# A transformer block on images: the expert stage in joint halves, its stores in runs of four tokens

**Trace summary.** One profiled execution on the slowest core, in us unless ns is written; L12 is line 12 of the kernel. 1 busy time (PEld: TensorE's weight loads), 2 busy tenths in 40 slices (PEclk: granted clock), 3 DMA queues, 4 the chain that ended last, 5 costly groups with the idle time before them and its releaser, 6 DMA issues.

```text
span 3333.7 us, 66302 instructions
## 1 busy us (share of the span) xinstructions
PE 2945.1 (88%) x23401; PEld 1256.6 (38%) x23401; DVE 2471.2 (74%) x3210; ACT 2199.2 (66%) x3825; POOL 619.7 (19%) x497
## 2 busy tenths in 40 slices
PE   3788888888878899999999999999999999999775
PEld 2444444444434233333333333333333333333354
DVE  6788888888856878778778778778777777787342
ACT  2477777677665477767767767777777776777520
POOL 0344444444430001101001001001001011011100
PEclk6899999999998899999999999999999999999876
DMA  3000000000008110110100100101101101100022
GB/s 84 6 15 14 14 14 14 14 14 14 14 16 317 37 21 1 21 21 1 21 18 4 21 10 12 21 2 21 21 2 20 21 2 21 21 1 1 7 39 39
DMA packets 130450, 81.57 MB, mean 24 GB/s; under 512 B 111284, under 2 KB 120085, under 8 KB 129173
## 3 DMA queue, kind: packets, MB, share of 16 engines
q1 hardware_dynamic: 128629, 78.26, 9.5%
q10 hardware_dynamic: 1568, 0.04, 0.0%
HBM read 39.57 MB, written 32.11 MB: 22 GB/s over the span
## 4 chain that ended last, share of the span: by engine, by line
PE 62%; issue 12%; DVE 11%; POOL 6%; ACT 6%; DMA 2%; ACTq 1%; POOLq 0%; SPq 0%; DVEq 0%
PE ps L1531 19%; PE ps L1508 16%; PE ps L1478 15%; DVE arena L1117 5%; POOL arena L512 3%; PE ps L1541 2%; POOL arena L518 2%; ACT arena L667 1%; PE ps L1358 1%; ACT L693 1%; DMA arena<-in_x 1%; POOL arena L528 1%; DVE arena L958 1%; DVE arena L964 1%; PE ps L1590 1%
## 5 line engine op out<-in xcount | busy, mean ns | idle before, releaser
L1117 DVE TENSOR_REDUCE arena<-ps 128x2 f32<-128x896 f32 (+1 forms) x1408 | 1483.5, 1082 | 429.5 <-PE ps L1478 415.6
L800 ACT ACTIVATE arena<-ps 128x512 f32<-128x512 f32 (+1 forms) x2464 | 1375.7, 595 | 519.0 <-PE ps L1508 506.8
L1508 PE MATMUL ps<-arena 97*128 97x512 f16 (+1 forms) x2800 | 894.5, 360 | 24.4 <-issue 19.8
L1478 PE MATMUL ps<-arena 96*128 96x448 f16 x2800 | 774.5, 359 | 35.9 <-DVE arena L1117 27.0
L1531 PE MATMUL ps<-arena 128*32 128x512 f32 (+1 forms) x6176 | 684.6, 521 | 17.6 <-DVE arena L1139 17.0
L1508 PEld LDWEIGHTS ps<-arena 97*128 97x128 f16 (+1 forms) x2800 | 254.4, 100 | 704.3 <-ACT arena L800 504.7
L1478 PEld LDWEIGHTS ps<-arena 96*128 96x128 f16 x2800 | 255.1, 99 | 326.4 <-DVE arena L1117 110.9
L577 POOL TENSOR_TENSOR tok<-arena,tok 128x128 f32 (+3 forms) x112 | 47.8, 427 | 1564.1 <-DVE arena L1139 1564.1
L518 POOL TENSOR_TENSOR arena<-arena 113x784 f32<-113x784 f32 x128 | 192.4, 1503 | 429.4 <-DVE arena L967 429.4
L1531 PEld LDWEIGHTS ps<-arena 128*32 128x32 f32 x6176 | 132.1, 111 | 254.2 <-ACT arena L800 144.2
L512 POOL TENSOR_TENSOR arena<-arena 113x784 f32<-113x784 f32 x128 | 192.2, 1502 | 130.6 <-DVE arena L958 130.6
(11 more groups left out here) (180 smaller groups left out, 2788.2 us busy)
## 6 DMA issues: line engine op xcount, KB each, us to landing
arena<-qk_scratch SPq DMA_DIRECT2D x96, 196.0 KB, 4.1
qk_scratch<-arena SPq DMA_DIRECT2D x16, 448.0 KB, 5.1
arena<-ximg SPq DMA_DIRECT2D x16, 400.0 KB, 7.0
arena<-in_x SPq DMA_DIRECT2D x4, 1568.0 KB, 8.3
xa_scratch<-arena SPq DMA_DIRECT2D x32, 196.0 KB, 1.9
res_scratch<-arena SPq DMA_DIRECT2D x32, 196.0 KB, 2.1
arena<-xa_scratch SPq DMA_DIRECT2D x4, 1568.0 KB, 8.2
arena<-res_scratch SPq DMA_DIRECT2D x4, 1568.0 KB, 11.8
```

The lines of the kernel that those rows point to most:

```text
L800: act.activation(pk[0:rows, x % DEPTH, QC * m:QC * m + n], ps[0:rows, w % SB, 0:n], ACT.Exp, scale=float(C) ** -0.5).then_inc(att["exp"], 1)
L1117: dve.tensor_reduce(mxp[0:rows, p, 2 * u:2 * u + k], ps[0:rows, at_:at_ + k, 0:KN], AX_X, ALU.max)\
L1478: last = pe.matmul(ps[0:rows, MB + 2 * (j % 2) + n % 2, 0:KN], q2[p][0:96, T * t:T * t + rows], k2[p][0:96, KN * m:KN * m + KN], start=Tru ...
L1508: last = pe.matmul(ps[0:rows, bank, at_ % QC:at_ % QC + chunk_cols(c)], k2[p][0:97, T * t:T * t + rows], q2[p][0:97, QC * c:QC * c + chunk ...
```

**Old kernel.**

| what | before |
|---|---|
| median of three runs | 3336.25 us |
| the profiled execution's own time | 3335.47 us |
| its span | 3333.7 us |
| PE, DVE, ACT, POOL busy, share of the span | 88%, 74%, 66%, 19% |
| mean granted TensorE clock | 0.949 |
| from the end of TensorE's attention work to the end of the span | 205 us |
| wait of the first expert transposes for the last image's normalisation | 12.6 us |
| a copy of 512 columns, ScalarE and VectorE, expert stage | 597 ns, 691 ns |
| ScalarE's pass over 3136 columns (L834) | 2.9 us |
| stores of the result | 50688 packets, 6.42 MB |

**Computes.**

```python
def _L1_ffn_ref(x, gate_w, gate_b, weight1, weight2):
    logits = jnp.einsum('bsd,ed->bse', x, gate_w) + gate_b
    probs = jax.nn.softmax(logits, axis=1)              # over the tokens
    vals, idx = jax.lax.top_k(probs.transpose(0, 2, 1), K)
    ...
    pooled = jnp.einsum('bked,bke->bed', gathered, topv)
    h = jnp.concatenate([pooled.transpose(1, 0, 2), ones], axis=-1)
    h = jax.nn.gelu(jnp.einsum('ebd,edh->ebh', h, weight1), approximate=False)
    h = jnp.concatenate([h, ones], axis=-1)
    out = jnp.einsum('ebh,eho->ebo', h, weight2)
    ...
    outputs = outputs.at[jnp.arange(Bn)[:, None], flat_idx].add(weighted)
...
t = t + _L1_attn_ref(_ln_t(t), ...)
t = t + _L1_ffn_ref(_ln_t(t), ...)
```

**Patch.** The expert stage now runs joint parts for both halves: the half of slots 8 to 15 first, then that of slots 0 to 7, for token columns and logits; then, half by half, the transposed weights and the pooled tokens; then hidden layer and output once for all 16 images; then both scatters. Each engine's order is written out for it. The pooling's products are 32 wide, one for each image and tile, where they were 128 wide for four images. The last image's normalisation goes from GpSimd to VectorE but for its power. Expert weights are loaded ahead of the attention's second image. Tokens stand in `tok` in another order, so that four tokens that follow each other in memory are on one partition, and a store writes them as one run of 512 bytes, after every four scattered tiles and for up to eight images at once; for that, ScalarE's copy of the attention's sums (`ua`) reads PSUM with a stride of four, and the transposes of the residual and of the selection read strided columns.

```diff
+        def row_cols(t):
+            return slice(QC * (t // 4) + t % 4, QC * (t // 4) + QC, 4) if t < NT - 1 else slice(S - TL, S)
+        def in_order(v, n):
+            return v.rearrange("p (i q) -> p q i", i=4) if n == QC else v
+        def as_rows(v, n):
+            return v.rearrange("p (q i) -> p q i", i=4) if n == QC else v
...
+        HALVES = (1, 0)
+        MH = S // 2
+        NP2 = -(-NT // 2)
+        def half_slot(o, b):
+            return PB * HALVES[o] + b
...
+            sp.dma_start(w1e, a["L1_ffn_weight1"].rearrange("e d h -> d e h")).then_inc(moe["weights"], 16)
+            sp.dma_start(w2e, a["L1_ffn_weight2"][:, 0:EH, :].rearrange("e h o -> h e o")).then_inc(moe["weights"], 16)
+            sp.dma_start(w2b, a["L1_ffn_weight2"][:, EH:EH + 1, :].rearrange("e h o -> (h o) e")).then_inc(moe["weights"], 16)
...
-            for h in range(B // PB):
-                sp.wait_ge(moe["add"], NT * (h + 1))
-                for k in range(PB * h, PB * (h + 1)):
-                    b = (k - 1) % B
-                    sp.dma_start(out_d[b, 0:(NT - 1) * T, :].rearrange("(t p) c -> p t c", p=T), tok[:, k, 0:NT - 1, :])\
-                      .then_inc(moe["stored"], 16)
-                    sp.dma_start(out_d[b, (NT - 1) * T:S, :], tok[0:TL, k, NT - 1, :]).then_inc(moe["stored"], 16)
-            sp.wait_ge(moe["stored"], 32 * B)
+            stores = [0]
+            def store(dst, src):
+                sp.dma_start(dst, src).then_inc(moe["stored"], 16)
+                stores[0] += 1
+            for o in range(2):
+                runs = [(PB - 1, PB, PB)] if HALVES[o] else [(B - 1, 0, 1), (0, 1, PB - 1)]
+                for c in range(NQ):
+                    sp.wait_ge(moe["add"], NP2 * o + min(2 * c + 2, NP2))
+                    for b, k, n in runs:
+                        if c < NQ - 1:
+                            store(out_d[b:b + n, QC * c:QC * (c + 1), :].rearrange("b (p i) c -> p b (i c)", i=4),
+                                  tok[:, k:k + n, 4 * c:4 * c + 4, :].rearrange("p b t c -> p b (t c)"))
+                        else:
+                            store(out_d[b:b + n, QC * c:S, :].rearrange("b p c -> p b c"), tok[0:TL, k:k + n, NT - 1, :])
+            sp.wait_ge(moe["stored"], 16 * stores[0])
...
-            center_slot(B)
-            normalize_slot(B)
+            pool.wait_ge(att["var"], B + 1)
+            pool.tensor_tensor(lnv[:, 4, :], lnv[:, 3, :], half[:, :], ALU.pow).then_inc(att["rstd"], 1)
...
-                act.activation(ua[:, 0:n], ps[:, AVB, 0:n], ACT.Copy).then_inc(att["acopy"], 1)
+                if n == QC:
+                    act.activation(ua[:, :].rearrange("p (i q) -> p i q", i=4),
+                                   ps[:, AVB, :].rearrange("p (q i) -> p i q", i=4), ACT.Copy).then_inc(att["acopy"], 1)
+                else:
+                    act.activation(ua[:, 0:n], ps[:, AVB, 0:n], ACT.Copy).then_inc(att["acopy"], 1)
...
+            def token_columns(o, n, gg):
+                f = o * NX + n
+                act.wait_ge(moe["xft"], 2 * f + gg + 1)
+                if f >= 3:
+                    act.wait_ge(moe["logit"], f - 2)
+                act.activation(as_rows(xft[:, f % 3, gg, 0:chunk_cols(n)], chunk_cols(n)),
+                               in_order(ps[:, 4 + 2 * (f % 2) + gg, 0:chunk_cols(n)], chunk_cols(n)), ACT.Copy)\
+                   .then_inc(moe[f"xftc{gg}"], 1)
+            def logits_copy(o, n):
+                f = o * NX + n
+                act.wait_ge(moe["logit"], f + 1)
+                act.activation(lg[o][:, QC * n:QC * n + chunk_cols(n)], ps[:, f % 3, 0:chunk_cols(n)], ACT.Identity,
+                               bias=gateb[:, 0:1]).then_inc(moe["logitc"], 1)
+            def token_exp(o):
+                act.wait_ge(moe["neg"], o + 1)
+                if o:
+                    act.wait_ge(moe["mk"], 2)
+                act.activation(pe_[:, :], lg[o][:, :], ACT.Exp, bias=st[:, o, 0:1], accum_out=st[:, o, 1:2])\
+                   .then_inc(moe["exp"], 1)
+            def token_scale(o):
+                act.wait_ge(moe["rsum"], o + 1)
+                for z in range(2):
+                    act.activation(pe_[:, MH * z:MH * z + MH], pe_[:, MH * z:MH * z + MH], ACT.Identity, scale=st[:, o, 2:3])\
+                       .then_inc(moe["scale"], 1)
+            def weights_copy(o):
+                for n in range(NX):
+                    k, rows = len(chunk_tiles(n)), tile_rows(4 * n)
+                    act.wait_ge(moe["mt"], NX * o + n + 1)
+                    if o and n == 0:
+                        act.wait_ge(moe["pool"], 1)
+                    act.activation(mt[0:rows, 4 * n:4 * n + k, :].rearrange("p t n -> p (t n)"), ps[0:rows, n % 4, 0:128 * k],
+                                   ACT.Copy).then_inc(moe["mtc"], 1)
+            def pooled_copy(o):
+                act.wait_ge(moe["pool"], o + 1)
+                for j in range(GB):
+                    last = act.activation(pooled[0:C, :, PB * o:PB * o + PB].rearrange("p e (g j) -> p j g e", j=GB)[:, j],
+                                          ps[C * j:C * j + C, 7, 0:2 * E].rearrange("p (g e) -> p g e", g=2), ACT.Copy)
+                last.then_inc(moe["poolc"], 1)
...
+            for n in range(NX):
+                token_columns(0, n, 0)
+                if n:
+                    logits_copy(0, n - 1)
+            logits_copy(0, NX - 1)
+            for n in range(NX):
+                if n == 1:
+                    token_exp(0)
+                if n == 5:
+                    token_scale(0)
+                token_columns(1, n, 0)
+                token_columns(1, n, 1)
+                if n:
+                    logits_copy(1, n - 1)
+            logits_copy(1, NX - 1)
+            weights_copy(0)
+            token_exp(1)
+            token_scale(1)
+            pooled_copy(0)
+            weights_copy(1)
+            pooled_copy(1)
+            expert_gelu()
...
+            def token_columns(n):
+                dve.wait_ge(moe["xft"], 2 * n + 2)
+                if n >= 3:
+                    dve.wait_ge(moe["logit"], n - 2)
+                dve.tensor_copy(as_rows(xft[:, n % 3, 1, 0:chunk_cols(n)], chunk_cols(n)),
+                                in_order(ps[:, 4 + 2 * (n % 2) + 1, 0:chunk_cols(n)], chunk_cols(n)))\
+                   .then_inc(moe["xftc1"], 1)
...
+            def top_tokens(o):
+                dve.wait_ge(moe["logitc"], NX * (o + 1))
+                dve.max(m8[:, o, :], lg[o][:, :]).then_inc(moe["top"], 1)
+                dve.wait_ge(moe["top"], o + 1)
+                dve.tensor_scalar(st[:, o, 0:1], m8[:, o, 0:1], -1.0, None, ALU.mult).then_inc(moe["neg"], 1)
+                dve.match_replace(mk[o][:, :], m8[:, o, :], lg[o][:, :], NEG).then_inc(moe["repl"], 1)
+                dve.wait_ge(moe["exp"], o + 1)
+                dve.reciprocal(st[:, o, 2:3], st[:, o, 1:2]).then_inc(moe["rsum"], 1)
+                dve.wait_ge(moe["repl"], o + 1)
+                for z in range(2):
+                    w = slice(MH * z, MH * z + MH)
+                    dve.wait_ge(moe["scale"], 2 * o + z + 1)
+                    dve.scalar_tensor_tensor(mk[o][:, w], mk[o][:, w], NEG, pe_[:, w], ALU.is_equal, ALU.mult)\
+                       .then_inc(moe["mk"], 1)
+            def expert_out():
+                dve.wait_ge(moe["out"], 1)
+                dve.wait_ge(moe["weights"], 48)
+                dve.tensor_tensor(eo[:, :].rearrange("p (b e) -> p b e", b=B),
+                                  ps[0:C, 5, 0:E * B].rearrange("p (e b) -> p b e", e=E),
+                                  w2b[:, :].rearrange("p (b e) -> p b e", b=1).broadcast_to([C, B, E]), ALU.add)\
+                   .then_inc(moe["outc"], 1)
...
+            def add_tiles(o, j):
+                k = half_slot(o, 0)
+                n, rows = min(2, NT - 2 * j), tile_rows(2 * j)
+                dve.wait_ge(moe["scat"], NP2 * o + j + 1)
+                v = tok[0:rows, k:k + PB, 2 * j:2 * j + n, :]
+                dve.tensor_tensor(v, v, ps[0:rows, (NP2 * o + j) % 4, 0:PB * C * n].rearrange("p (t b c) -> p b t c", b=PB, c=C), ALU.add)\
+                   .then_inc(moe["add"], 1)
+            token_columns(0)
+            dve.memset(pooled[C:C + 1, :, :], 1.0).then_inc(moe["ones"], 1)
+            token_columns(1)
             sum_slot(B)
             mean_slot(B)
+            token_columns(2)
+            center_last()
+            token_columns(3)
+            square_last()
+            token_columns(4)
             square_sum(B)
             variance_slot(B)
...
+            token_columns(5)
+            token_columns(6)
+            normalize_last()
+            top_tokens(0)
+            top_tokens(1)
+            expert_out()
+            for o in range(2):
+                for j in range(NP2):
+                    add_tiles(o, j)
...
+                    tokens_of(rgr[g % 2], g, n, 3, prep["rt"], row_cols)
...
+            def token_columns(o, n):
```

(123 more changed lines are left out.)

81 lines of the change are left out of this document (27 added, 54 removed).

**Forecast.** The serial 205 us expert tail after attention was the target; overlapped and joint stages would reach scatter's end at 3237 us and stores' end near 3247, 87 us less. Predicted 3250 us, range 3235 to 3273.

**Effect.** Run time went down by 2.8%.

| | before | changed |
|---|---|---|
| median | 3337.22 us (4 runs) | 3243.1 us (4 runs, 3240.7 to 3244.04) |
| ratio, 95% interval | | 0.9719 (0.9705 to 0.9732) |
| span of the profiled execution | 3333.7 us | 3242.5 us |
| end of TensorE's attention work | 3128.63 us | 3132.53 us |
| from there to the end of the span, the tail | 205.1 us | 110.0 us |

The kernel became 94 us faster. The tail became 95.1 us shorter, and the attention ended 3.9 us later, which makes the 91.2 us between the two spans. These 3.9 us are not put down to the change: in the eight profiles of this study the end of TensorE's attention work lies anywhere from 3125.8 to 3132.5 us, and five kernels whose attention has the same instructions as the changed kernel's fill that whole range.

What follows compares the result with a forecast made beforehand.

Steps and rivals of the forecast that it cites:

- Both selections of tokens hidden: Expert stage: selecting a half, four VectorE passes of about 14 us, runs beside the other half's logits and pooling.
- the old wait of 12.6: Start of expert stage: first half's token columns and logits fill most of the 12.6 us wait for the last image's normalisation.
- first half's logits done: Expert stage, new tail: the first half's logits run to about 3146 us.
- second half's logits done: Expert stage: second half's logits to 3166 us, ScalarE making three 0.6 us copies a chunk, exp and scaling between.
- first pooling done: Expert stage: weight transposes and copies to 3171 us, then the first half's pooling to 3181, no dearer than 11.8 us.
- second pooling done: Expert stage: the second half's transposes and pooling run to 3197 us.
- scatter begins: Expert stage: experts and blocks, run once for all images, are finished at 3210 us.
- scatter done: End of expert stage: the scatter stays 2 x 13.75 us of TensorE, to 3237 us.
- the 112 copies that the forecast called sorting: Attention: 112 sorting copies of 0.6 us each replace plain ones, and the attention itself should not move.
- the end of the stores: Final store beside the scatter: starts near 3212 us, 6.4 MB take 28 to 35 us with pauses, ending near 3247.
- about 13 us: Expert stage: hidden, output and transposes run once rather than twice, about 13 us less.
- The strongest way to a slower kernel: Attention loop: strided reads hold ScalarE, 0.9 us more each, 100 us come back, 3350 us; slower overall given 0.03.

**Why the prediction was right.**

The measured time is 3243.1 us and the forecast was 3250, in a range from 3235 to 3273. The main cause of the 94 us is that the expert stage lost its serial order and its exposed last store: from the end of TensorE's attention work to the end of the span it took 205.1 us before and 110.0 after. Four parts of that, each measured by itself:

- The stores in runs of 512 bytes, streamed behind the scatter. Put back to 128 bytes in the changed kernel they cost 24.4 us; as the only change to the old kernel they gain 22.9 us. The forecast had 17.5 to come from here: 27.5 us of stores at the end, of which 10 stayed.
- Both selections of tokens hidden behind other work: exposed again, they cost 22.7 us. The forecast had about 14 us for each, with ScalarE's exp and scaling added to the second half. Exposed, the first cost 13.6 and the second 12.4 us, and without exp and scaling the second half ran 3.7 us shorter.
- The first half's columns and logits beside the last image's normalisation: made to wait, they cost 12.4 us, of which 9.0 are the later start of the second half and the rest a wait that this order brings in. The forecast said most of the old wait of 12.6.
- Experts once for 16 images: done twice, 10.5 us more, of which 9.7 lie in the experts themselves.

These add up to 70 of the 95.1 us. Each part was taken away alone, so the sum leaves out what two parts do to each other; only for the stores were both sides measured, 24.4 and 22.9. The other 25 were not isolated. In the traces of the two kernels they lie where the forecast had only partly put them: columns and logits in a pipeline of chunks (22.1 and 19.6 us for the two halves before; 13.9 for the first now, and 15.8 for the second in the kernel whose ScalarE had neither exp nor scaling in that stretch), and the experts' output, whose bias products went away: 6.6 us before each time, 1.9 now. These two alone would be some 12 and 9 us by an estimate from these rows; smaller terms of both signs stand beside them, the pooling's narrow products among them with 1.6, as wide ones in their place made that stretch 33.6 us long instead of 32.0.

Step by step against the forecast, in us after the attention's end, since that end moved by itself:

| step | forecast | measured |
|---|---|---|
| first half's logits done | 17.4 | 13.9 |
| second half's logits done | 37.4 | 35.5 |
| first pooling done | 52.4 | 50.5 |
| second pooling done | 68.4 | 67.5 |
| scatter begins | 81.4 | 79.2 |
| scatter done | 108.4 | 104.5 |
| end | 118.4 | 110.0 |

Every stage came in the order of the forecast, and the end 8.4 us earlier. The first half was put too long by 3.5 us and the second too short by 1.6 (20.0 forecast, 21.6 measured, with 2.9 us in which TensorE waited for the last image's normalisation, for which the sum had no term); that the steps behind them lie within 2.2 us of the forecast is in part luck, as these misses have opposite signs. The pooling with its narrow products was put no dearer than the old 11.8 us, and so it was, with 9.6 and 9.8 us, though with pauses that the forecast did not have. The attention was expected not to move, and nothing shows that it did; of the 112 copies that the forecast called sorting, 96 sort, as the last chunk of an image is copied plainly.

Three terms were mis-sized. The largest is the end of the stores: I gave them 28 to 35 us and so 10 us beyond the scatter, from the mean rate of a queue with many kinds of packets, some 15 bytes/ns on each of 16 engines, and with pauses on top. The rate was nearly right: measured in the middle of the scatter, from 3217 to 3237 us, they ran at 264 GB/s, 16.5 bytes/ns on each. What did not come is the pauses: the stores kept up with the products and were done 5.4 us after them. That is 4.6 of the 8.4 us. The scatter itself was taken over at twice the first half's 13.75 us; the two halves had taken 27.2 together. It took 25.3 now that both run without a break, though with strided reads, and 24.3 with plain ones. The view of windows of the changed kernel, with its length and busy us of PE, PEld, DVE, ACT and POOL, the granted clock, DMA share and GB/s:

```profile
3200.00:3211.00 11.00, 9.06 (x66) 8.85 (x66) 0.41 (x1) 2.53 (x6) 0.00 (x0) 0.50 0.01 1
3211.00:3217.00 6.00, 5.48 (x17) 4.59 (x18) 2.54 (x5) 0.00 (x0) 0.00 (x0) 0.61 0.01 3
3217.00:3237.00 20.00, 20.00 (x86) 19.16 (x84) 14.35 (x22) 0.00 (x0) 0.00 (x0) 1.00 0.96 264
```

The clock was at its lower level (0.50, 1.2 GHz) through the experts' small products, still mostly so in the first 6 us of the scatter, and at 2.4 GHz for the rest. Before, each half of the scatter had to start that way: a clock of 0.57 and 0.63 in its first 6 us and 1.00 after that, a mean of 0.80 over the 15 us around each. One addition for two tiles, instead of one for each, changed with it, and what each is worth was not separated. The third miss is a saving that was put too low: I gave "about 13 us" for experts run once. From the kernel before, its chain of waits:

```profile
3196.15 5.45 PE ps L1670 x32
...
3277.21 7.01 PE ps L1670 x32
...
3292.43 13.40 PE ps L1685 x50
```

From the first hidden product to the scatter it was 13.7 us (to 3209.81) and 15.2 us (to 3292.43) before, and it is 10.8 now, 18.1 less. The forecast had not counted the dropped bias products, which were about half of the 6.6 us of the experts' output each time. In its sum this counts for little, since it put 13 us from the second pooling to the scatter and 11.8 were measured.

That packets of 512 bytes would pay is also what the Trainium skill states, in "DMA: Bandwidth & Descriptors", section Specifications, which gives 512 bytes as the least transfer for full line rate. The traces agree in direction: about 280 GB/s at 512 bytes, 145 at 128. No run here tried larger packets, so that 512 is enough is not shown.

The strongest way to a slower kernel, strided reads that hold ScalarE in the attention, did not come: its sorting copy takes 590 ns over 90 of them, the plain one before took 591.

**What to carry to other kernels.**

Before a stage is made faster, ask what may run beside it: here 35 of the 70 us that were isolated came from an order in which a selection of one half and the normalisation of one image run beside products of the other half, and they came although ScalarE's part became the limit of one stretch. A last store is on the path by nature; store in runs long enough, and chunk by chunk as results come, and what shows is the last chunk. When small products cost by their number, join the batches; but hundreds of tiny ones in straight code can cost pauses of their own, here 10.8 us in all, for which the supply of instructions is the likely cause. Narrow products were still no dearer here than wide ones.

**What the runs showed of the hardware that I had not expected.**

- TensorE seems to outrun its instructions. The narrow pooling products (200 a half, two records each, counted here by records) took 10 to 16 ns each in bursts. After a first burst of 145 or 231, each further one was of 127 or 128 products (with as many weight loads, 256 instructions) up to the next pause of 1.8 to 2.5 us; the five pauses sum to 10.8 us, four in the poolings and one ahead of the transposes between them. Five kernels with these products show the same burst lengths, also one in which TensorE had stood idle for 13.2 us just before. The instruction queue moved 6 packets of some 16 KB between 3168 and 3200 us. The cause is inferred from the count, the packets, and the pauses' absence with a quarter of the products; no run changed the supply itself. The Trainium skill, "Advanced Engine Details and Errata", section ISA Cache, gives a cache line of 16 KB, 256 instructions. The trace agrees: between two pauses lie 127 or 128 products and as many loads.
- A strided weight load is slower. In the scatter 128 columns at a stride of four take 329 ns to load, and 209 ns in the kernel whose columns lie together, at a mean granted clock of 0.92 and 0.89; in the residual's and tokens' transposes, of which half became strided, the mean rose from 143 to 174 ns. It was mostly hidden behind the products: the scatter took 25.3 us against 24.3.
- ScalarE reads PSUM with a stride of four elements at no price: 598 ns for a sorted copy of 512 columns in the expert stage, 597 for a plain one before.
